# A retention slot in another order: states and transposes ahead of the diagonal products on TensorE, the plain copy ahead of the square on ScalarE

## The chip, the cores and the metric

One core of a Trainium2 chip runs the whole program. The metric is the device time of one execution in microseconds (us). Inputs and outputs are float32 in device memory. Three runs of the kernel before gave a median of 651.41 us. All work is in one launch; the five engines (TensorE, VectorE, ScalarE, GpSimd, SyncE) each run a stream of instructions in its own order and meet only at semaphores.

## What is computed

```python
xn = layernorm(x)                       # x: 8 sequences x 1024 tokens x 128
# retention, 16 heads of 8
Q, K, V = xn @ WQ.T, xn @ WK.T, xn @ WV.T      # per head
Q, K = xpos_rotate(Q), xpos_rotate(K)
QKD = (Q @ K.T) * decay_mask            # gamma_h ** (i - j) for i >= j, else 0
R = group_norm(QKD @ V, gamma, beta, 16)
s = R @ WO
# mixture of 8 experts, the best 2 per token
combine = softmax over the top 2 of (xn @ gate_w.T + gate_b)
g = silu(sum_e combine_e * (gelu(xn @ w1_e + b1_e) @ w2_e + b2_e))
out = x + s * g
```

## The kernel before

The 8192 tokens are 64 tiles of 128. The program has four stages, which overlap at their borders: layer norm with the gate's logits and the transposes of the normalised tokens; retention; the experts; the last sum. Beside the retention stage GpSimd scatters the normalised rows, by an indirect transfer for each tile and choice (128 in all, L425), to the place of their expert in device memory; the experts' stage reads them from there in 72 tiles of 256 rows.

**The retention stage** works on pairs of tiles: 32 pairs of 256 tokens, four to a sequence. Retention is computed in chunks of 64 tokens. In a chunk, scores of keys with queries are masked by the causal mask and multiplied with the values (the diagonal products, `within`); what comes from earlier chunks is a state of 8 by 8 numbers for each head, which the chunk's queries are multiplied with (`cross`). Each chunk adds a difference to the state: its keys times its values (`delta`, for even chunks and then for odd ones); VectorE scales and scans them into states. Decay and rotation are in the tables `cos` and `sin`, by which VectorE multiplies the projected queries and keys (`rotate`).

The stage is pipelined by hand over slots. In slot n, each engine works on several pairs at different steps, and every engine has the order of its slot written out in a function `slot`:

- TensorE: `variance(n)`, `scores(n+2)`, `within(n+1)`, `delta(n+3)` even and odd, `turn(n+3)` (four transposes of the rotated queries and keys), `cross(n+1)`, `project_qk(n+4)`, `through_wo(n)` (the product with WO), `project_v(n+4)`.
- ScalarE: the square root of the variance, `spread_v(n+2)`, `q_by_head(n+3)` (four copies of the transposed queries, each masked for one head of four, into `qz`), `square(n+1)`, `q_and_k(n+3)` (the plain copy of transposed queries and keys into `qk`), `r_out(n+1)`, the output of the retention into `s_all`, `v_out(n+4)`, and the load of the inputs of pair n+6.
- VectorE: reciprocal (n), `delta_out(n+3)`, `normed(n)`, `masked(n+2)` (four multiplications with the causal mask), `rotate(n+4)`, `states(n+3)`.

The banks of PSUM tie them together. The transposes and the value projection share bank BB: `project_v(n+4)` waits until both copies of pair n+3, `qz` and `qk`, have been taken from it. The two halves of `delta` and the projection of queries and keys share bank BA, which VectorE reads in `delta_out` and in `rotate`. `within` and `cross` add up in bank BR, from which `square` and `r_out` read. The copy `q_and_k(m)` also waits for `cross(m-2)`, since there are two buffers of `qk`; in slot n, with m = n+3, that is `cross(n+1)`, of the same slot. `delta` of the odd chunks waits for that of the even ones, by a semaphore. `delta` and `turn` both wait for the rotated rows `qf` and for the copied values.

Four slots with little work run inside the first stage, slots 0 to 3 are written out, and most of the rest is a loop with two slots in its body on TensorE and four on the others.

Of the kernel before, what the change touches and what calls it, by code (L numbers as in the profile page):

```python
# [88 lines left out]
def moe_retention(nc, x, WQ, WK, WV, WO, gamma, beta, gate_w, gate_b, w1, b1, w2, b2, tables, out, AT):  # L89
# [8 lines left out]
    def sem(n):  # L98
        if n not in sems:
            sems[n] = ctx.enter_context(nc.semaphore(n))  # L100
        return sems[n]
# [37 lines left out]
    with ctx:  # L139
# [327 lines left out]
        def _(eng):  # L467
# [15 lines left out]
            def q_and_k(m, par):  # L483

                eng.wait_ge(sem("turned"), m + 1)
                if due(m - 1):
                    eng.wait_ge(sem("retained"), m - 1)
                eng.activation(qk[:, par].rearrange("p k t -> p (k t)"), BB[:], ACT.Copy).then_inc(sem("qk_kept"), 1)  # L488

            def q_by_head(m, par):  # L490

                eng.wait_ge(sem("turned"), m + 1)
                for hh in range(4):
                    ins = eng.activation(qz[:, par, hh], BB[:, 0:2 * P], ACT.Identity, scale=T("hmask")[:, hh:hh + 1])  # L494
                ins.then_inc(sem("qz_kept"), 1)
# [35 lines left out]
            def slot(i, q):  # L531

                n = QPS * i + q
                rolled = not isinstance(n, int)
                last, mid, front = rolled or n >= 0, rolled or 0 <= n + 3 < NPAIR, rolled or n + 4 < NPAIR
                back = rolled or 0 <= n + 1 < NPAIR
                if last:
                    eng.wait_ge(sem("variances"), n + 1)
                    if due(n):
                        eng.wait_ge(sem("gn_rstd"), n)  # L540
                    eng.activation(stdv[:], BST[:, 0:2 * P], ACT.Sqrt, bias=T("eps")).then_inc(sem("gn_std"), 1)  # L541
                if rolled or 0 <= n + 2 < NPAIR:
                    spread_v(n + 2, q % 2)
                if mid:
                    q_by_head(n + 3, (q + 3) % 2)
                if back:
                    square(n + 1)
                if mid:
                    q_and_k(n + 3, (q + 3) % 2)
                if back:  # L550
                    r_out(n + 1, (q + 1) % 2)
                if last:
                    eng.wait_ge(sem("through_wo"), n + 1)
                    eng.activation(s_all[:, ds(2 * n, 2), :].rearrange("p a d -> p (a d)"), BST[:, 2 * P:4 * P], ACT.Copy).then_inc(sem("s_kept"), 1)
                if front:
                    v_out(n + 4, q % 2)
                    if rolled or n + 6 < NPAIR:
                        eng.dma_start(xin[:, q % 2], s_all[:, ds((n + 6) * 2, 2), :].rearrange("p a d -> p (a d)")).then_inc(sem(f"xn_T_in{q % 2}"), 16)
# [352 lines left out]
        def _(eng):  # L911
# [67 lines left out]
            def turn(m):  # L979

                eng.wait_ge(sem("rotated"), m + 1)
                eng.wait_ge(sem("v_kept"), m + 1)
                for w in range(2):
                    for a in range(2):
                        ins = eng.transpose(BB[:, w * 256 + a * P:w * 256 + (a + 1) * P], qf[:, a, w], ident)  # L985
                ins.then_inc(sem("turned"), 1)

            def scores(n, par):

                eng.wait_ge(sem("qz_kept"), n + 1)  # L990
                if due(n):
                    eng.wait_ge(sem("scores_masked"), 4 * n)
                for c in range(4):
                    t = slice(c * CH, c * CH + CH)
                    for pr in range(2):
                        for g in range(4):
                            f = slice(32 * g, 32 * g + 32)
                            ins = mm(BS[g][CH * pr:CH * pr + CH, c * 128:(c + 1) * 128], qk[f, par, 1, t], qz[f, par, pr::2, t], start=True, stop=True)  # L998
                ins.then_inc(sem("scores"), 1)
# [42 lines left out]
            def slot(i, p):  # L1042

                n = 2 * i + p
                rolled = not isinstance(n, int)
                last, mid, front = rolled or n >= 0, rolled or 0 <= n + 3 < NPAIR, rolled or n + 4 < NPAIR
                back = rolled or 0 <= n + 1 < NPAIR
                if last:
                    variance(n)
                if rolled or 0 <= n + 2 < NPAIR:  # L1050
                    scores(n + 2, p)
                if back:
                    within(n + 1, 1 - p)
                if mid:
                    delta(n + 3, 1 - p, 0)
                    delta(n + 3, 1 - p, 1)
                    turn(n + 3)
                if back:
                    cross(n + 1, 1 - p)
                if front:  # L1060
                    project_qk(p, n + 4, i + 3)
                if last:
                    through_wo(n)
                if front:
                    project_v(p, n + 4)
# [113 lines left out]
```

## Time and profile before

| | |
|---|---|
| median of 3 runs (lowest, highest) | 651.41 us (650.55, 653.56) |
| the profiled execution | 650.7 us, its span 648.4 us |
| TensorE, weight loads, VectorE, ScalarE, GpSimd busy | 83%, 72%, 67%, 51%, 51% |
| mean granted clock of TensorE | 0.928 |
| the chain of waits, by engine | TensorE 70%, ScalarE 8%, VectorE 8%, issue 7%, DMA 4% |

From the page, the span in 40 slices of 16.2 us:

```profile
PE   4877988799999999988599999999999999996000
DVE  6856679799999999999324454455554554553576
ACT  5743655566666666666245545545545445444121
POOL 6630051577777777750026656665666656655000
PEclk9985699899999999998789999999999999999555
```

A digit is the busy share of a slice in tenths; the last line is TensorE's granted clock in tenths. The retention slots run from about the third slice to the nineteenth (44 to 318 us), where VectorE (DVE) and TensorE (PE) both show nines. The experts follow to about 600 us, with TensorE full and VectorE half empty, and the last four slices are the final sum, bound by transfers. A busy share does not say what ends a wait; the rows further down do.

### The profile page before, as it was taken

The page shows a single profiled execution, that of the slowest core. Times are in us where ns is not written, and L with a number is a line of the kernel's source. Part 1 is how long each engine was busy: PE and PEld are TensorE (multiplying, and loading weights), DVE is VectorE, ACT ScalarE, POOL GpSimd, SP SyncE. Part 2 cuts the span into 40 slices and gives each one's busy share as a digit, 9 for nine tenths or more (in the row PEclk, how much of TensorE's full clock was granted, in tenths as well). Part 3 has the DMA queues.
Part 4 walks back from the last instruction along what each step waited for, and adds up shares of the span by engine and source line. Part 5 has one row for each costly group of instructions (what it writes and reads, how often), then busy time and mean ns, then how long its engine had stood idle before and what let it go on. Part 6 is the DMA issues. An engine that isn't in the chain of part 4 may idle for free.

```text
span 648.4 us, 24494 instructions
## 1 busy us (share of the span) xinstructions
PE 540.0 (83%) x8812; PEld 469.8 (72%) x8812; DVE 433.9 (67%) x1312; ACT 332.5 (51%) x897; POOL 330.8 (51%) x367
## 2 busy tenths in 40 slices
PE   4877988799999999988599999999999999996000
PEld 3766766677777777776489999999999999996000
DVE  6856679799999999999324454455554554553576
ACT  5743655566666666666245545545545445444121
POOL 6630051577777777750026656665666656655000
PEclk9985699899999999998789999999999999999555
DMA  8600013772222222223037777777777777771897
GB/s 231 225 10 17 11 52 104 221 206 70 70 70 71 67 70 79 71 77 134 9 108 258 240 232 252 247 244 258 245 234 254 246 235 252 240 241 38 238 309 230
DMA packets 101730, 104.86 MB, mean 162 GB/s; under 512 B 13862, under 2 KB 87089, under 8 KB 101568
## 3 DMA queue, kind: packets, MB, share of 16 engines
q1 hardware_dynamic: 88672, 83.41, 41.1%
q0 software_dynamic: 8704, 17.06, 8.1%
q10 hardware_dynamic: 4320, 3.93, 1.9%
q8 instruction: 21, 0.34, 0.2%
q14 instruction: 13, 0.11, 0.1%
HBM read 34.16 MB, written 24.44 MB: 90 GB/s over the span
## 4 chain that ended last, share of the span: by engine, by line
PE 70%; ACT 8%; DVE 8%; issue 7%; DMA 4%; SPq 1%; POOL 1%; ACTq 0%; DVEq 0%; POOLq 0%
PE bank L1132 20%; PE bank L1141 20%; PE bank L998 6%; PE bank L1014 5%; ACT qz L494 4%; DMA work<-y_d 4%; PE bank L976 3%; PE bank L959 3%; PE bank L1033 3%; PE bank L985 3%; PE bank L1122 3%; ACT qk L488 2%; PE bank L932 1%; DVE bst L650 1%; PE bank L950 1%
## 5 line engine op out<-in xcount | busy, mean ns | idle before, releaser
L445 POOL DMA_INDIRECT y_d<-work,yi x144 | 140.4, 975 | 150.9 <-DVE work L864 118.4
L425 POOL DMA_INDIRECT xs_d<-work,posu x128 | 123.5, 965 | 56.7 <-issue 38.7
L1132 PE MATMUL bank<-work 128*128 128x256 f32 x576 | 139.3, 385 | 2.8 <-ACT work L612 2.4
L1141 PE MATMUL bank<-work 128*128 128x128 f32 x1152 | 140.9, 276 | 0.5 <-DVE work L858 0.5
L1141 PEld LDWEIGHTS bank<-work 128*128 128x128 f32 x1152 | 134.9, 192 | 0.8 <-DVE work L858 0.7
L858 DVE TENSOR_TENSOR work<-bank,work 128x256 f32<-128x256 f32 x72 | 30.6, 425 | 132.3 <-PE bank L1141 132.3
L1132 PEld LDWEIGHTS bank<-work 128*128 128x128 f32 x576 | 105.6, 193 | 15.2 <-issue 2.6
L612 ACT ACTIVATE work<-bank,work 128x256 f32<-128x256 f32 x288 | 112.8, 481 | 0.4 <-PE bank L1132 0.4
L605 ACT ACTIVATE work<-bank 128x256 f32<-128x256 f32 x72 | 27.7, 384 | 138.2 <-PE bank L1122 138.2
L494 ACT ACTIVATE qz<-bank,tab 128x256 f32<-128x256 f32 x128 | 50.2, 475 | 73.0 <-PE bank L985 73.0
L740 DVE TENSOR_TENSOR xall<-bank,tab 128x512 f32<-128x512 f32 x128 | 78.9, 676 | 0.0
L724 DVE RECIPROCAL rstd<-stdv 128x256 f32<-128x256 f32 x32 | 55.4, 1730 | 10.0 <-ACT stdv L541 10.0
L950 PE MATMUL bank<-wqk,xin 128*128 128x256 f32 x128 | 39.1, 431 | 7.6 <-issue 3.0
L864 DVE TENSOR_TENSOR work<-work,weight 128x256 f32<-128x256 f32 x72 | 43.7, 607 | 2.5
L998 PE MATMUL bank<-qz,qk 32*64 32x128 f32 x2048 | 44.7, 299 | 0.7 <-DVE logits L667 0.7
L998 PEld LDWEIGHTS bank<-qz,qk 32*64 32x64 f32 x2048 | 35.9, 140 | 12.0 <-issue 11.2
L514 ACT ACTIVATE xall<-vpl 64x128 f32<-64x128 f32 x128 | 39.1, 305 | 1.3 <-ACT vpl L503 0.2
L1014 PE MATMUL bank<-xall 128*32 128x64 f32 x2048 | 38.4, 228 | 0.9 <-issue 0.9
L1014 PEld LDWEIGHTS bank<-xall 128*32 128x32 f32 x2048 | 32.9, 114 | 7.3 <-issue 7.2
L950 PEld LDWEIGHTS bank<-wqk,xin 128*128 128x128 f32 x128 | 23.1, 200 | 12.7 <-issue 7.8
L959 PE MATMUL bank<-wvc,xin 128*128 128x128 f32 x128 | 22.8, 303 | 10.9 <-ACT qk L488 10.9
L632 ACT ACTIVATE work<-work 128x512 f32<-128x512 f32 x16 | 10.1, 630 | 41.2 <-DVE work L884 41.2
(139 smaller groups left out, 793.2 us busy)
## 6 DMA issues: line engine op xcount, KB each, us to landing
work<-stagef SPq DMA_DIRECT2D x72, 578.0 KB, 3.5
work<-xs_d SPq DMA_DIRECT2D x72, 132.0 KB, 3.1
xall<-in_x SPq DMA_DIRECT2D x32, 256.0 KB, 3.6
work<-y_d SPq DMA_DIRECT2D x32, 256.0 KB, 4.2
out<-work SPq DMA_DIRECT2D x16, 256.0 KB, 3.3
xin<-s_all ACTq DMA_DIRECT2D x30, 128.0 KB, 2.0
y_d<-work,yi POOLq DMA_INDIRECT x144, 2.9
tab<-tables SPq DMA_DIRECT2D x1, 2242.0 KB, 10.4
```

Source lines behind the costliest of these rows:

```text
L425: eng.indirect_dma_start(xs_d, bass.IndirectOffsetOnAxis(ap=posu[:, t, k:k + 1], axis=0), xn[:, t, :], None).then_inc(sem(f"rows_sent{j % ...
L445: eng.indirect_dma_start(y_d, bass.IndirectOffsetOnAxis(ap=yi[:, b, s:s + 1], axis=0), yb[:, b, s, :], None, bounds_check=TOPK * TOK - 1, ...
L494: ins = eng.activation(qz[:, par, hh], BB[:, 0:2 * P], ACT.Identity, scale=T("hmask")[:, hh:hh + 1])
L612: eng.activation(hT[:, par, c], BS[c][:, par * ET:(par + 1) * ET], ACT.Gelu, bias=wb[:, b, FF + c:FF + c + 1]).then_inc(sem("hidden"), 1)
L724: eng.reciprocal(rstd[:], stdv[:]).then_inc(sem("gn_rstd"), 1)
L740: eng.tensor_tensor(prob[:, par, g].rearrange("p (b t) -> p b t", t=CH), BS[g][:].rearrange("p (b t) -> p b t", t=CH), causal, ALU.mult).t ...
L864: eng.tensor_tensor(yb[:, b], ya[:], weight[:, b].rearrange("p (s o) -> p s o", o=1).broadcast_to([P, ES, DM]), ALU.mult).then_inc(sem("we ...
L950: ins = mm(BA[:, a * 256:(a + 1) * 256], xin[:, par, a * P:(a + 1) * P], wqk[:].rearrange("p k d -> p (k d)"), start=True, stop=True)
L998: ins = mm(BS[g][CH * pr:CH * pr + CH, c * 128:(c + 1) * 128], qk[f, par, 1, t], qz[f, par, pr::2, t], start=True, stop=True)
L1014: mm(BR[f, t], vexp[:, par, c, g].rearrange("p u w -> p (u w)")[:, 16 * u:16 * u + 32], prob[:, par, g, o:o + CH], start=(c == 0 and u == ...
L1132: mm(BS[c][:, par * ET:(par + 1) * ET], wb[:, b, c * P:(c + 1) * P], xT[:, par], start=True, stop=True).then_inc(sem("layer1"), 1)
L1141: ins = mm(bank[:, s * DM:(s + 1) * DM], hT[:, par, c, s * P:(s + 1) * P], wb[:, b, W1W + c * DM:W1W + (c + 1) * DM], start=(c == 0), stop ...
```

## The change

In TensorE's slot, both halves of `delta` and the transposes move ahead of `within`, and the transposes stand between the two halves. In ScalarE's slot, `q_and_k` moves ahead of `square`. Line numbers after the edits fall by 2 (ScalarE's end, TensorE) or 3 (behind TensorE's slot).

```diff
--- before.py
+++ after.py
@@ -543,11 +543,9 @@
                     spread_v(n + 2, q % 2)
                 if mid:
                     q_by_head(n + 3, (q + 3) % 2)
+                    q_and_k(n + 3, (q + 3) % 2)
                 if back:
                     square(n + 1)
-                if mid:
-                    q_and_k(n + 3, (q + 3) % 2)
-                if back:
                     r_out(n + 1, (q + 1) % 2)
                 if last:
                     eng.wait_ge(sem("through_wo"), n + 1)
@@ -1049,13 +1047,12 @@
                     variance(n)
                 if rolled or 0 <= n + 2 < NPAIR:
                     scores(n + 2, p)
+                if mid:
+                    delta(n + 3, 1 - p, 0)
+                    turn(n + 3)
+                    delta(n + 3, 1 - p, 1)
                 if back:
                     within(n + 1, 1 - p)
-                if mid:
-                    delta(n + 3, 1 - p, 0)
-                    delta(n + 3, 1 - p, 1)
-                    turn(n + 3)
-                if back:
                     cross(n + 1, 1 - p)
                 if front:
                     project_qk(p, n + 4, i + 3)
```

TensorE, one slot of the loop, before (L976 is `delta`, eight products for each half, L985 the transposes, L1014 `within`, L1025 `cross`):

```order
L998 MATMUL bank<-qz,qk 64x128 x32
L1014 MATMUL bank<-xall 32x64 x32
L968 REGISTER_ALU
L976 MATMUL bank<-vpl,qf 32x32 x16
L985 MATMUL bank<-tab,qf 128x128 x4
L1025 MATMUL bank<-qk,sg 32x64 x16
```

and after the change (L974 is `delta`, L983 the transposes, L1012 `within`, L1023 `cross`):

```order
L996 MATMUL bank<-qz,qk 64x128 x32
L966 REGISTER_ALU
L974 MATMUL bank<-vpl,qf 32x32 x8
L983 MATMUL bank<-tab,qf 128x128 x4
L974 MATMUL bank<-vpl,qf 32x32 x8
L1012 MATMUL bank<-xall 32x64 x32
L1023 MATMUL bank<-qk,sg 32x64 x16
```

The 32 diagonal products went from ahead of the states and transposes to behind them, and the four transposes went in between the even and the odd states.

ScalarE, one slot of the loop, before (L494 the four copies by head, L529 the square, L488 the plain copy, L522 `r_out`):

```order
L494 ACTIVATE qz<-bank,tab 128x256 x4
L529 ACTIVATE sqr<-bank 128x256
L488 ACTIVATE qk<-bank 128x512
L522 ACTIVATE rsb<-bank 128x256
L554 ISA
L554 ACTIVATE s_all<-bank 128x256
```

and after the change:

```order
L494 ACTIVATE qz<-bank,tab 128x256 x4
L488 ACTIVATE qk<-bank 128x512
L529 ACTIVATE sqr<-bank 128x256
L522 ACTIVATE rsb<-bank 128x256
L552 ISA
L552 ACTIVATE s_all<-bank 128x256
```

Square and plain copy changed places; what stands around them is as before. VectorE, GpSimd and SyncE keep their order.

## Rows read from the trace of the kernel before

**Rows 1.** Stretches: length, busy TensorE, weight loads, VectorE, ScalarE, GpSimd, clock, DMA share, GB/s

```profile
120.00:160.00 40.00, 33.85 (x1036) 27.35 (x1028) 34.49 (x65) 23.71 (x68) 30.48 (x32) 1.00 0.63 180
160.00:200.00 40.00, 36.62 (x1160) 29.68 (x1158) 37.40 (x68) 25.21 (x73) 30.43 (x32) 1.00 0.22 73
```

**Rows 2.** The waits, 128 to 280 us: who for whom, us, times, longest

```profile
DVE dst L697 <- PE bank L976: 9.7, 20, 1.0
PE bank L959 <- ACT qk L488: 7.7, 20, 0.4
PE bank L976 <- PE bank L976: 5.1, 20, 0.5
```

**Rows 3.** Timeline: start, us, instruction, idle before; TensorE's variances opening slots 6, 26

```profile
128.08 0.67 PE L1033 MATMUL bank<-sqr,tab 128*128 128x256 f32 x2 [0.22 <-ACT s_all L554]
...
279.77 0.67 PE L1033 MATMUL bank<-sqr,tab 128*128 128x256 f32 x2
```

**Rows 4.** Timeline, TensorE, one steady slot

```profile
219.12 0.67 PE L1033 MATMUL bank<-sqr,tab 128*128 128x256 f32 x2
...
221.00 1.14 PE L1014 MATMUL bank<-xall 128*32 128x64 f32 x64
222.07 0.33 PE L976 MATMUL bank<-vpl,qf 64*32 64x32 f32 x16
222.68 0.33 PE L976 MATMUL bank<-vpl,qf 64*32 64x32 f32 x16 [0.29 <-PE bank L976]
222.94 0.66 PE L985 MATMUL bank<-tab,qf 128*128 128x128 f32 x4
223.53 0.69 PE L1025 MATMUL bank<-qk,sg 32*32 32x64 f32 x32
...
225.11 0.61 PE L1039 MATMUL bank<-wog,rnT 128*128 128x128 f32 x4
226.11 0.68 PE L959 MATMUL bank<-wvc,xin 128*128 128x128 f32 x4 [0.39 <-ACT qk L488]
```

**Rows 5.** Timeline, ScalarE, the same slot

```profile
223.63 1.57 ACT L494 ACTIVATE qz<-bank,tab 128x256 f32<-128x256 f32 x4 [2.08 <-PE bank L985]
...
225.34 0.62 ACT L488 ACTIVATE qk<-bank 128x512 f32<-128x512 f32 x1
...
226.08 0.43 ACT L554 ACTIVATE s_all<-bank 128x256 f32 x1
```

**Rows 6.** Timeline, VectorE, the same slot and the end of the one ahead

```profile
218.44 0.67 DVE L711 TENSOR_TENSOR t<-bank,tab 128x512 f32<-128x512 f32 x1
...
219.81 0.69 DVE L717 TENSOR_TENSOR qf<-t 128x512 f32<-128x512 f32 x1
...
220.84 1.72 DVE L724 RECIPROCAL rstd<-stdv 128x256 f32<-128x256 f32 x1
...
223.07 0.40 DVE L697 TENSOR_TENSOR dst<-bank,tab 128x128 f32<-128x128 f32 x1 [0.46 <-PE bank L976]
```

**Rows 7.** Timeline, VectorE, a slot without the scatter

```profile
290.38 1.73 DVE L724 RECIPROCAL rstd<-stdv 128x256 f32<-128x256 f32 x1
...
292.05 0.38 DVE L697 TENSOR_TENSOR dst<-bank,tab 128x128 f32<-128x128 f32 x1
...
297.37 1.73 DVE L724 RECIPROCAL rstd<-stdv 128x256 f32<-128x256 f32 x1
```

**Rows 8.** The waits, 40 to 128 us

```profile
PE bank L959 <- ACT qk L488: 3.0, 5, 1.2
PE bank L976 <- PE bank L976: 1.6, 9, 0.2
```

**Rows 9.** Timeline, TensorE, the slots' end and the experts' start

```profile
302.05 0.80 PE L1033 MATMUL bank<-sqr,tab 128*128 128x256 f32 x2 [1.60 <-ACT s_all L554]
...
318.11 0.69 PE L1122 MATMUL bank<-tab,work 128*128 128x128 f32 x2 [0.47 <-ACT s_all L554]
```

**Rows 10.** Timeline, SyncE's queue, the first read of scattered rows

```profile
287.18 0.37 SPq L295 DMA_DIRECT2D work<-xs_d  x1
```


## The prediction, made before the changed kernel was run

> **What bounds the kernel now.** I read the page first (busy shares, then the 40 slices), then TensorE's waits over the stretch in which retention slots repeat, then one slot row by row on TensorE, ScalarE and VectorE, and last the rows where the repetition ends.
>
> The edit touches only the retention slots, which lie between 44 and 318 us of the span. In their steady part no engine is at its limit by its own work: VectorE is busy 37.40 of 40 us, TensorE 36.62 and ScalarE 25.21, at granted clock 1.00 [rows 1]. From 128.08 to 279.77 us there are 20 slots, so a slot takes 151.69 / 20 = 7.58 us [rows 3]. In each of them three things wait [rows 2]: TensorE before the value projection (L959) for ScalarE's copy of queries and keys, 7.7 us in 20 slots = 0.39; TensorE before the odd-chunk states (L976) for its own even-chunk ones, 5.1 / 20 = 0.26; VectorE before it takes the states (L697), 9.7 / 20 = 0.49 (0.57 counted by start times, below).
>
> What holds all three is one ring. In rows 4 and 5 the reader is to follow it: the transposes (L985) end at 222.94 + 0.66 = 223.60, ScalarE starts its four head copies at 223.63, then squares, then starts the plain copy at 225.34 and ends it at 225.96; TensorE's value projection, which overwrites the bank that both copies read, starts at 226.11; behind it come variance, scores, the products within the chunks (L1014), even states, odd states, and the transposes again. Turned to durations: ScalarE 223.60 to 226.11 = 2.51, TensorE from the value projection to the end of the next transposes the other 5.07. TensorE has only L1025, L950 and L1039 to lay beside the 2.51 and they run out 0.39 too soon.
>
> **The change part by part.** No instruction is added or removed; queues on SP and POOL are untouched, and the load of the next inputs that ScalarE issues keeps its place at the slot's end.
>
> *Transposes and states ahead of the products within the chunks.* The products (1.07 us from L1014's start to L976's [rows 4]) leave the ring's 5.07 and stand behind the transposes. Between the transposes' end and the value projection TensorE now has odd states, L1014, L1025, L950 and L1039 instead of the last three: 1.07 + about 0.3 more cover, where 0.39 was lacking. The wait at L959 goes, 0.39. The wait of odd states for even ones goes too, since 0.59 us of transposes (222.94 to 223.53) stand between: 0.26 to 0.29.
>
> *The plain copy ahead of the square.* It saves the ring the square's share of 223.63 to 225.34. It has a cost: the copy's wait for the cross products of the slot (it overwrites what they read) used to be met before it was reached and now is real. With V the start of a slot's variance, from rows 4: even states take the place that the products within had, V + 1.88 (221.00 - 219.12); transposes 0.26 behind them (222.94 - 222.68), odd states 0.59 behind those (223.53 - 222.94) = V + 2.73, products within at V + 3.0 to 3.15, cross + 1.07 and at an end 0.69 later = V + 4.8 to 4.95. The head copies start at V + 2.8 + 0.03 and take at most the 1.71 to the old plain copy, so they are over at V + 4.5 and ScalarE waits some 0.4 for the cross products. The copy ends at V + 5.6, L1039 starts at V + 5.7 to 5.8 and the value projection at V + 6.3 to 6.4: 0.7 to spare. So the wait is free, and the price if that cover were gone is nothing until 0.7 is used up, and from there what is over in each slot.
>
> *What is late next.* Three limits lie close together.
> - TensorE itself: 7.58 - 0.39 - 0.29 = 6.90. The products within now follow the 16 short odd-state products instead of the 64 scores, so that up to 0.17 of their start may show: 6.90 to 7.07.
> - TensorE with ScalarE: the variance waits for L554, which reads L1039's result; L1039 starts at V + 5.7 to 5.8, lasts 0.61, L554 0.43, and from ScalarE's end to TensorE's start 0.15 pass (225.96 to 226.11 [rows 4, 5]): V + 6.9 to 7.05.
> - VectorE without its wait. Here the trace has a direct witness: after the steady part it waited for nothing, with a start-to-start of its reciprocal of 297.37 - 290.38 = 6.99 [rows 7]; from reciprocal to L697 that slot took 1.67 against 2.23 in the steady one [rows 6], and 7.58 - (2.23 - 1.67) = 7.02 gives the same.
> VectorE's turn from L711 to the rotated rows' end is 218.44 to 220.50 [rows 6]. Even states need these rows and now come 1.07 earlier: wanted at V + 1.88, and with VectorE as the pace they are ready at about V + 1.9 to 2.0. That is a wait of 0.1 that takes up TensorE's slack, not more.
> I take 7.08, a little over the largest mean: three limits within 0.1 rarely interlock without loss. Gain 0.50 a slot, 20 slots: 10.0 (bounds 7.00 and 7.30: 11.6 and 5.6).
>
> *Slots outside.* Before 128 us TensorE lost 3.0 us at L959 and 1.6 at L976 to the same two waits [rows 8]. Part of it comes back as a wait for VectorE, for the routing's own steps or for the half clock; I take half, 2.3 (0 to 4.6). At the end, slots 26 to 28 were already at VectorE's pace, save that the last variance waited 1.60 for L554 [rows 9], behind transposes that now come sooner: 0.3 more. After 302 us no transposes are left and nothing changes, except that a shorter idle may keep the clock up for one slot: 0.5 (0 to 1.5).
>
> *Is the gain kept?* The experts start on TensorE at 318.11 [rows 9], after the last retention output. Their rows come by GpSimd's scatter, over before the first read at 287.18 [rows 10]: about 31 us of room, where about 13 is wanted. Afterwards TensorE is the chain (lines 1132 and 1141 have 20% of the span each), and the 330 us to the end only move.
>
> A rule that speaks against this. GpSimd was busy 30.48 and 30.43 us with 32 sends in each 40, whether VectorE was busy 34.49 or 37.40 [rows 1], so a busier VectorE did not slow the scatter. The Trainium skill, page "SBUF — State Buffer", section "SBUF: two separate sides", says that GpSimd cannot write the descriptors of its transfers while VectorE holds the shared port pair. By that rule a VectorE with no gaps could stretch the scatter by the 7% that the slot shrinks, some 11 us; even then its 31 us of room would hold it, and the trace bears the rule out for these operations in no row, so it gets no term.
>
> Sum: 10.0 + 2.3 + 0.3 + 0.5 = 13.1 off the profiled execution's 650.7 us (span 648.4), which is 0.7 under the median 651.41. That gives 637.6 for an execution like the profiled one, and 638.0 for a median.
>
> **The rivals.**
> *TensorE becomes the bound and the gain is smaller.* Transposes fill the whole array while the state products use half its rows, and the change puts them between the two halves, so two borders of this sort are new (even states to transposes, odd states to products). For it: no row shows these borders. Against: the borders that the trace has, odd states to transposes and transposes to cross, took 0.26 and 0.59 from start to start without idle. At 0.15 to 0.2 each the slot would be 7.25 to 7.3: gain 5.6 to 6.6 and less before, about 643. The Trainium skill, page "TensorE: Matmul & The Clock Gate", section "Part 2: What happens when you issue a matmul", says that a weight load is pulled ahead of running products when their row groups don't conflict; the new borders do conflict, so that rule points to this rival.
>
> *The wait at L959 only changes its cause.* If the cross products ended so late that the plain copy held up the value projection, the slot would stay near 7.5. It needs 0.7 more than the rows give. Then about 649.
>
> *Slower.* One ring has grown: rotated rows, even states, transposes, odd states, products within, cross, key projection, rotation. The products within used to stand ahead of it and are now in it. Worked out: even states to cross 0.26 + 0.59 + 0.3 + 1.07 = 2.2, on to L1039 1.58 and a tail of L950 0.2, rotation 2.06, and 0.2 between engines: 6.25. It decides from 7.58, so it would need 1.35 more a slot, for instance if VectorE's masks (which stand ahead of the rotation in its queue) were started late by scores that now meet a waiting TensorE. At 0.25 over, 28 slots, 7 us: 658. Nothing in the rows puts it there.
>
> *More gain.* The pace of 7.00 holds, and the waits before 128 us go whole: about 634.
>
> **How the numbers follow.** Forecast (pace 7.0 to 7.15) 0.55; TensorE bound 0.25; same wait by another cause 0.07; slower 0.05; more gain 0.08. The likeliest gives 638.0. The range 633.5 to 644.5 leaves out what is near no change or slower, 0.12, and a little at the low end. Half a per cent, about 3.3 us, is what a measurement of this kernel can tell from no change: faster 0.88, same 0.07, slower 0.05.
>
> **What would show it.** In the steady part: variance starts 7.0 to 7.15 us apart; no idle ahead of the value projection for ScalarE's copy and none of the odd states for even ones; instead a short wait of the even states for VectorE's L717 or of the variance for ScalarE's L554; VectorE without idle at L697; ScalarE waiting about 0.4 before the plain copy, for the cross products. Experts' first transpose near 305. It would be wrong if the even states waited 0.5 or more, if transposes or products lengthened at the new borders, or if the experts' start were held by loads instead of by the last output.

## The result and the profile after

The changed kernel takes 628.34 us (median of 4 runs, 624.43 to 631.08) against 651.98 for the kernel before beside it (4 runs): a ratio of 0.963, 95% interval 0.957 to 0.970. The direction and the mechanism in the steady slots were as forecast; the size was not. The sum of the forecast was 13.1 us less, 23.6 came, and the time lies below the range's lower end of 633.5. A ratio is not the quotient of the two medians (for TensorE's order alone that would be 0.960), and it leaves out runs more than 1.5% above the fastest of their kernel, which are two of the four with the transposes behind both states.

The profiled execution of after took 624.43 us, with a span of 622.2. It is the fastest of the four, which matters below. Its chain of waits has another make-up than before:

```profile
PE 54%; DVE 27%; issue 9%; DMA 5%; ACT 2%; SPq 1%; POOL 1%; DVEq 0%; ACTq 0%; POOLq 0%
```

Before, TensorE had 70% of the chain, ScalarE 8% and VectorE 8%. Now VectorE (DVE) has 27%, and most of the steady part of the retention is on it. The page's view of the 40 slices says the same; each digit is a tenth of a slice:

```profile
PE   3866998999999999986899999999999999994000
DVE  6958889999999999994255544455554455542676
PEclk9998999999999999997899999999999999998555
```

One steady slot on TensorE, by the timeline of after (start, us, engine, line, what, and the idle ahead of it). It answers to [rows 4]:

```profile
198.24 0.67 PE L1031 MATMUL bank<-sqr,tab 128*128 128x256 f32 x2 [0.22 <-ACT s_all L552]
198.84 1.21 PE L996 MATMUL bank<-qz,qk 32*64 32x128 f32 x64
200.13 0.33 PE L974 MATMUL bank<-vpl,qf 64*32 64x32 f32 x16
200.39 0.66 PE L983 MATMUL bank<-tab,qf 128*128 128x128 f32 x4
200.98 0.33 PE L974 MATMUL bank<-vpl,qf 64*32 64x32 f32 x16
201.24 1.10 PE L1012 MATMUL bank<-xall 128*32 128x64 f32 x64
202.27 0.69 PE L1023 MATMUL bank<-qk,sg 32*32 32x64 f32 x32
202.89 1.13 PE L948 MATMUL bank<-wqk,xin 128*128 128x256 f32 x4
203.85 0.61 PE L1037 MATMUL bank<-wog,rnT 128*128 128x128 f32 x4
204.30 0.61 PE L957 MATMUL bank<-wvc,xin 128*128 128x128 f32 x4
205.13 0.67 PE L1031 MATMUL bank<-sqr,tab 128*128 128x256 f32 x2 [0.22 <-ACT s_all L552]
```

The reader is to see that both idle stretches of before are gone, the one ahead of the value projection (now L957) and the one ahead of the second half of the states (L974); that the two new borders, even states to transposes and odd states to the products within (L1012), take 0.26 us each from start to start; and that one wait of 0.22 is new, that of the variance for L552. VectorE shows what this slot is bound by (stretches: length, busy TensorE, weight loads, VectorE, ScalarE, GpSimd, clock, DMA share, GB/s), to be held against [rows 1]:

```profile
160.00:200.00 40.00, 37.96 (x1184) 30.92 (x1172) 39.80 (x78) 28.69 (x81) 30.24 (x33) 1.00 0.22 72
```

Where the 26.2 us between the two spans went, by the variance that opens a slot. Slot 6 opened at 128.08 and now opens at 114.77: 13.3. The 20 slots from there took 151.69 and take 139.39 (254.16 - 114.77), 6.97 each: 12.3. Slots 26 to 28 took 22.28 and take 21.27: 1.0. From slot 29 to the experts' first transpose 16.06 and 15.45: 0.6. What comes behind it is 1.0 longer. So half of the gain lies ahead of slot 6, where the forecast had 2.3. Slot 0 opens 3.8 us earlier (70.9 to 67.1) and takes 7.9 us instead of 11.6; slots 2 to 4 are 2.7 us shorter together, and slot 5 is 3.0 us shorter.

### The profile page after: what moved, and what is told of

Same layout as the page of the kernel before. It is cut to its first block, busy times and chain, and to the rows that moved or that the text cites. A ratio compares the mean times of both kernels' runs of the same rounds, so it can differ in the third digit from the quotient of the medians.

```text
span 622.2 us, 24489 instructions
## 1 busy us (share of the span) xinstructions
PE 521.4 (84%) x8812; PEld 455.7 (73%) x8812; DVE 430.2 (69%) x1312; ACT 337.0 (54%) x897; POOL 332.2 (53%) x367
## 4 chain that ended last, share of the span: by engine, by line
PE 54%; DVE 27%; issue 9%; DMA 5%; ACT 2%; SPq 1%; POOL 1%; DVEq 0%; ACTq 0%; POOLq 0%
PE bank L1129 21%; PE bank L1138 20%; DVE xall L738 9%; DMA work<-y_d 4%; DVE rstd L722 4%; PE bank L1119 3%; DVE t L713 3%; DVE t L709 2%; PE bank L1012 1%; DVE sg L703 1%; DVE bst L648 1%; PE bank L930 1%; PE bank L948 1%; PE bank L1031 1%; PE bank L996 1%
## 5 line engine op out<-in xcount | busy, mean ns | idle before, releaser
L425 POOL DMA_INDIRECT xs_d<-work,posu x128 | 124.9, 975 | 59.8 <-issue 38.7
L494 ACT ACTIVATE qz<-bank,tab 128x256 f32<-128x256 f32 x128 | 50.1, 474 | 20.6 <-PE bank L983 20.6
L948 PE MATMUL bank<-wqk,xin 128*128 128x256 f32 x128 | 37.2, 413 | 5.6 <-DVE dst L695 4.3
L996 PE MATMUL bank<-qz,qk 32*64 32x128 f32 x2048 | 39.7, 279 | 0.7 <-DVE logits L665 0.7
L996 PEld LDWEIGHTS bank<-qz,qk 32*64 32x64 f32 x2048 | 31.8, 130 | 11.1 <-issue 11.0
L1012 PE MATMUL bank<-xall 128*32 128x64 f32 x2048 | 36.9, 221 | 2.2 <-issue 2.1
L1012 PEld LDWEIGHTS bank<-xall 128*32 128x32 f32 x2048 | 31.0, 110 | 4.6 <-issue 3.4
L630 ACT ACTIVATE work<-work 128x512 f32<-128x512 f32 x16 | 10.1, 630 | 42.8 <-DVE work L882 42.8
L369 POOL TENSOR_SCALAR work<-xall,bmv,rstd 128x128 f32<-128x128 f32 x32 | 24.9, 789 | 10.1 <-issue 8.9
L488 ACT ACTIVATE qk<-bank 128x512 f32<-128x512 f32 x32 | 19.1, 598 | 19.7 <-PE bank L1023 19.7
```

Source lines behind the costliest of these rows:

```text
L425: eng.indirect_dma_start(xs_d, bass.IndirectOffsetOnAxis(ap=posu[:, t, k:k + 1], axis=0), xn[:, t, :], None).then_inc(sem(f"rows_sent{j % ...
L948: ins = mm(BA[:, a * 256:(a + 1) * 256], xin[:, par, a * P:(a + 1) * P], wqk[:].rearrange("p k d -> p (k d)"), start=True, stop=True)
L1012: mm(BR[f, t], vexp[:, par, c, g].rearrange("p u w -> p (u w)")[:, 16 * u:16 * u + 32], prob[:, par, g, o:o + CH], start=(c == 0 and u == ...
```

## The experiments

All times are medians, each beside runs of the kernel before on the same chip; a ratio is to those runs, whose medians lay between 648.91 and 651.98. Landmarks, in us, from the one profiled execution of each kernel: the start of slots 0, 1, 5 and 6, the mean of slots 6 to 25, and the experts' first transpose.

| kernel | slot 0 | slot 1 | slot 5 | slot 6 | mean slot | experts | time | ratio |
|---|---|---|---|---|---|---|---|---|
| before | 70.9 | 82.6 | 117.7 | 128.1 | 7.58 | 318.1 | 651.98 | 1 |
| changed kernel | 67.1 | 75.0 | 107.4 | 114.8 | 6.97 | 290.9 | 628.34 | 0.963 |
| TensorE's order alone | 68.6 | 76.5 | 108.3 | 115.1 | 6.97 | 290.5 | 624.33 | 0.963 |
| ScalarE's order alone | 70.9 | 80.3 | 114.6 | 126.1 | 7.62 | 316.3 | 648.30 | 0.996 |
| new order from slot 4 | 71.7 | 81.2 | 114.8 | 126.5 | 7.03 | 303.7 | 636.47 | 0.979 |
| new order before slot 4 | 67.0 | 74.6 | 107.7 | 120.8 | 7.67 | 311.3 | 644.37 | 0.987 |
| transposes behind both states | 67.5 | 76.5 | 108.8 | 121.8 | 7.26 | 304.7 | 635.18 | 0.970 |
| new order in slots -4 to -1 | 68.3 | 77.8 | 112.2 | 122.9 | 7.59 | 311.8 | 645.71 | 0.994 |
| before, 7 products added | 69.2 | 79.7 | 115.3 | 126.9 | 7.59 | 316.4 | 649.52 | 1.000 |
| changed, 7 products added | 68.0 | 76.2 | 111.0 | 123.1 | 7.02 | 301.3 | 634.21 | 0.978 |
| changed kernel again | 68.7 | 77.3 | 109.8 | 116.9 | 6.97 | 292.8 | 625.68 | 0.966 |
| changed, late staging | 67.4 | 76.1 | 108.2 | 115.3 | 6.96 | 290.7 | 623.60 | 0.961 |
| before, late staging | 71.0 | 80.7 | 114.7 | 122.1 | 7.59 | 312.4 | 646.89 | 0.997 |
| changed, late staging, WO first | 66.9 | 75.7 | 107.2 | 115.0 | 6.98 | 291.4 | 624.42 | 0.962 |
| changed, late staging, half reciprocal | 67.7 | 75.9 | 108.4 | 115.4 | 6.79 | 291.7 | 627.13 | 0.965 |
| the same, WO first | 67.9 | 75.8 | 107.0 | 116.3 | 6.63 | 288.4 | 623.43 | 0.959 |
| before, late staging, half reciprocal | 69.0 | 79.5 | 114.6 | 122.5 | 7.60 | 310.4 | 645.00 | 0.990 |

### Which of the two edits does it

TensorE's order alone leaves ScalarE as it was, in the order below; ScalarE's order alone is the other half:

```diff
                     q_by_head(n + 3, (q + 3) % 2)
                 if back:
                     square(n + 1)
                 if mid:
                     q_and_k(n + 3, (q + 3) % 2)
```

> TensorE in the new order, ScalarE in the old (square ahead of the plain copy). Ring theory: the square waits for the cross products and the plain copy stands behind it, 0.26 us later than in the changed kernel; the 0.7 us to spare covers it. Steady slot 6.95 to 7.05 us, the three or four microseconds' difference to the changed kernel at most: 626 to 632. Rival (the two edits need each other): the square now holds the plain copy and with it the value projection, steady slot 7.2 or more, over 635.

> ScalarE in the new order, TensorE in the old. Ring theory: the ring loses only the square's 0.26 us a slot, so the steady slot goes from 7.58 to about 7.32, with a wait of 0.13 left at the value projection; 20 slots give 5.2, so 644 to 647. Rival: the square does not delay the copy in effect, slot 7.5 and over, 650.

TensorE's order alone has the steady slot of the changed kernel to 0.01 us and the same ratio, so the new order on ScalarE adds nothing that these runs can tell. Its time came out a little under the 626 to 632 expected: three runs at 621.6 to 624.6 and one at 631.6. ScalarE's order alone was a miss: 7.62 us a slot, not 7.32. Its timeline says why; two rows of ScalarE, three of TensorE:

```profile
201.19 0.61 ACT L488 ACTIVATE qk<-bank 128x512 f32<-128x512 f32 x1
...
202.20 0.43 ACT L552 ACTIVATE s_all<-bank 128x256 f32 x1
...
199.06 0.66 PE L983 MATMUL bank<-tab,qf 128*128 128x128 f32 x4
...
201.95 0.68 PE L957 MATMUL bank<-wvc,xin 128*128 128x128 f32 x4
202.77 0.46 PE L1031 MATMUL bank<-sqr,tab 128*128 128x256 f32 x1
```

The plain copy was over earlier and the value projection started without idle, but the variance behind it then stood for L552, which ends at 202.63 in ScalarE's queue. From the transposes' end to the variance it is 199.72 to 202.77 = 3.05 us; in the kernel before it is 223.60 [rows 4] to 226.66, 3.06:

```profile
226.66 0.67 PE L1033 MATMUL bank<-sqr,tab 128*128 128x256 f32 x2
```

Whichever way the five ScalarE instructions are ordered, all of them stand between the transposes and the variance. The wait at the value projection had hidden that second ring, and the plain copy's place in it could save nothing.

### Where in the program the gain lies

The condition below is that of the new order from slot 4; for the other two kernels it is `not rolled and n < 4` and `not rolled and n < 0`. The old order stands behind `else`, cut here, and ScalarE's slot has the same condition.

```diff
+                if rolled or n >= 4:
+                    if mid:
+                        delta(n + 3, 1 - p, 0)
+                        turn(n + 3)
+                        delta(n + 3, 1 - p, 1)
+                    if back:
+                        within(n + 1, 1 - p)
+                        cross(n + 1, 1 - p)
+                else:
...
```

> New order in both engines from slot 4 on, the old order before. Theory A (13 us of the gain belong to the order of the slots before the loop: full clock there and fewer code waits): the half clock between 50 and 82 us stays, variance of slot 6 near 128, steady slot 6.97, time 637 to 640. Rival B (the early gain came by chance of the clock in that execution and is not tied to the order): slot 6 anywhere between 115 and 128, time near that of the changed kernel in some runs.

> New order only before slot 4, old order in the loop and behind it. Theory A: clock full from 58 us on, variance of slot 4 near 100 instead of 108, slot 6 at 115 to 120, steady slot 7.58, time 638 to 643. Rival B: slot 4 near 108 as before and 650.

> New order only in the four slots of the pipeline's start (-4 to -1), the old order from slot 0 on. If those slots decide whether the half clock comes (it fell at about 50 us before), clock 1.00 from 60 us on, slot 0 at about 67 and slot 1 at 75 instead of 71 and 83, time 641 to 646. If the clock depends on slots 0 and 1 themselves, slot 0 at 67 but the half clock from there as before, slot 1 near 79, time 646 to 650.

The new order from slot 4 on gives 0.979 and the new order before it 0.987; their product, 0.966, is about what both together give, so nearly all of it adds. Both early landmarks go with the order of the slots: with the old order slot 5 opened at 114.6 to 115.3 in five of six profiles (117.7 in that of before), with TensorE's new one at 107.0 to 109.8 in nine profiles, or 111.0 with products added. About 7 us of the 13.3 thus go with the order, about 3 are the longer course of that one execution of before, and 3 are slot 5, which comes further down. The longer course is slot 0 with 11.6 us instead of 9.4 to 9.7 in four other profiles of the old order, and slot 4 with 9.3 instead of 7.7 to 8.2 in all six others; in both the granted clock was lower than there. The kernel with the new order in slots -4 to -1 alone opened slot 0 at 68.3 but needed 9.6 us for it, where the old order needs 9.4 to 11.6 and the new one 7.6 to 9.0. So the order in the slots ahead lets slot 0 open earlier and makes it no shorter; how much its length gains by its own order and how much by the clock, the next section tells apart.

### The clock

The granted clock was at its lower level, 1.2 GHz, from 49.9 to 63.5 us and again from 70.4 to 80.6 in the profile of before, and at 2.4 GHz between; in that of after it was low only from 55.6 to 59.0. Columns as above, before:

```profile
50.00:55.00 5.00, 4.16 (x103) 3.40 (x103) 3.57 (x9) 0.58 (x2) 0.00 (x0) 0.50 0.00 0
...
75.00:80.00 5.00, 4.82 (x109) 3.80 (x100) 2.98 (x6) 1.96 (x6) 0.00 (x0) 0.50 0.01 3
```

I took it for the cause of the early gain and gave TensorE work where it idled. One of the three places; the products go into a free bank and are never read:

```diff
+                if not rolled and n == -2:
+                    keep_busy(3)
                 if front:
                     project_qk(p, n + 4, i + 3)
```

> The kernel before with 7 extra products of 128x256 on TensorE that nobody reads, laid where it waited: 2 ahead of the value projection of slot -3 (wait 1.21 us), 2 ahead of the last logits (1.23), 3 ahead of the key projection of slot -2 (1.90). It tests the clock by itself. If idle stretches at 46 to 58 us bring the half clock and the half clock costs some 7 us by slot 2: slot 2 at 86 to 88 instead of 92.7 and time 643 to 647, though work was added. If the clock fell for another reason: slot 2 at 93 or later, time 650 to 653.

> The changed kernel with the same 7 extra products. Its clock was at half only between 55 and 58 us, so at most 1 us is to be had; the runs of the changed kernel spread over 6.6 us (624.4 to 631.1). If that spread is whether the half clock comes, the runs of this kernel all lie at 623 to 626. If it has another cause (code waits between 100 and 115 us), they spread as before.

The added work bought no time, but this did not test the clock. In the kernel before with the products the granted clock was 1.00 from 50 to 60 us, and slot 0 opened at 69.2, 1.7 us earlier than the 70.9 of ScalarE's order alone, which has the old order on TensorE and had a clock of 0.55 there. Then the clock fell inside slot 0 instead (0.73 over that slot), slot 0 took 10.5 us, and slot 1 took 11.4 instead of 10.1, with a wait of 1.01 us put down to "issue". Slot 2 opened at 91.1 against 90.4.

What the clock costs in slot 0 can be read by setting the 17 profiles side by side. Length of slot 0 in us, by the granted clock over it:

| clock in slot 0 | old order on TensorE | new order on TensorE |
|---|---|---|
| 1.00 | no profile | 7.6 to 8.2 (six profiles) |
| 0.80 to 0.84 | 9.4 to 9.7 (four) | 8.7 to 9.0 (four) |
| 0.73 | 10.5 (two) | no profile |
| 0.59 | 11.6 (before) | no profile |

TensorE hardly waits in this slot, so its rows set the length. The same 64 score products of slot 0 in the two profiles of the changed kernel, the first at the higher level of the clock, the second at the lower:

```profile
67.74 1.21 PE L996 MATMUL bank<-qz,qk 32*64 32x128 f32 x64
...
69.80 2.01 PE L996 MATMUL bank<-qz,qk 32*64 32x128 f32 x64
```

So of the 3.7 us by which slot 0 is shorter in after, about 2 are the low clock of that one execution of before, 0.8 the step from 0.82 to 1.00 (8.7 to 7.9 us in the two profiles of the changed kernel), and 0.4 to 1.0 the order at an equal clock. Whether the new order also brings the higher clock is open: it had 1.00 in slot 0 in six profiles of ten, the old order in none of seven.

The changed kernel with added products had a clock of 1.00 from 30 to 80 us and missed its expectation by 8 to 11 us all the same. Its profile shows idle of another kind, 3.40 us in slot 5 and this in slot 2:

```profile
92.86 0.33 PE L1023 MATMUL bank<-qk,sg 32*32 32x64 f32 x3 [2.02 <-issue]
```

### A wait for code in slot 5

"issue" is idle time that no semaphore explains. On TensorE such waits stand mostly in the middle of a row of equal products, and in two profiles of the same kernel at the same instruction. In slot 5 they are the largest:

```profile
126.37 0.59 PE L950 MATMUL bank<-wqk,xin 128*128 128x256 f32 x2 [2.96 <-issue]
```

is before, with the staging of the experts' weights by SyncE begun at 116.03; the next row is after, where it began at 109.39:

```profile
113.06 0.59 PE L948 MATMUL bank<-wqk,xin 128*128 128x256 f32 x2 [0.47 <-issue]
```

and this is the new order before slot 4, where it began at 108.45:

```profile
118.30 1.01 PE L958 MATMUL bank<-wqk,xin 128*128 128x256 f32 x2 [5.15 <-issue]
```

In the eight profiles with a wait over 2 us there it ended 9.3 to 10.3 us behind the start of the staging, whatever the kernel. In the three of the changed order that had 0.5 or none, slot 5 had opened 1.8 to 2.0 us ahead of the staging's start; with 1.2 us ahead (transposes behind both states) the wait was 4.96. With 0.75 us ahead (new order before slot 4) it was 5.15. So I held the staging back; the line behind the added one is cut short:

```diff
             eng.wait_ge(sem("routed"), 1)
+            eng.wait_ge(sem("s_kept"), 9)
             eng.dma_start(stage[:, :, 0:FF], w1...)
```

> The changed kernel once more, beside the next three. Code theory: in slot 5 TensorE fetches the second half of the loop's code; if it asks before the weights' staging starts (at 109.39 in the first profile, slot 5 at 107.41) it waits about 0.5, if it asks later it is held until 9 to 10 us after the staging's start, 3 to 5 us more. Then runs fall in two groups, near 624 to 626 and near 630 to 632. Clock theory: the spread comes from the half clock ahead of slot 0 and is gradual.

> The changed kernel, with SyncE's staging of the experts' weights held until 9 pairs are through (about 135 us instead of 109). Code theory: no code wait over 1 us on TensorE in slot 5, all runs at 621 to 626, none near 631, variance of slot 6 at 113 to 116. Clock theory: the same spread as the changed kernel, 624 to 631.

> The kernel before, with the same hold. Code theory: its wait of 2.96 us in slot 5 (and 1.17 in slot 4, if that one has the same cause) goes, time 645.5 to 648 against 650 to 651. Rival (the waits come from the zeroing and the scatter, not the staging): 650 as before, with the wait still there.

The changed kernel has run 8 times by now: five between 622.5 and 626.1, three between 630.6 and 631.4, none between. With the late staging the runs are 622.7 to 625.2, and with the product with WO first as well 623.3 to 625.6: eight runs, none in the upper group. No run of the upper group was profiled, so that this wait makes it is inferred from the two gaps and from its absence here. The kernel before loses its wait in slot 5 too, the slot's 10.4 us became 7.3, and the median goes from 648.91 to 646.89. Its smaller waits in slots 3 and 4 (0.92 and 0.91) stay; they fall into the time in which rows are zeroed. Not every wait in slot 5 goes with the staging: in the two kernels with late staging and WO first it was 1.00 and 1.55 us, the latter with the half reciprocal.

That it is code can be read in the trace. Its DMA view lists packets of a kind `instruction`. In the profile of before there is none between 116 and 124 us, where the staging's packets come in, and this one between 124.0 and 125.1 (queue and kind: packets, MB, share of the 16 engines):

```profile
q8 instruction: 1, 0.02, 6.0%
```

It holds 16 KB, begins at 124.03 and ends at 125.09; TensorE goes on at 126.37, 1.28 us later. The 17 profiles have 41 waits of over 0.6 us put down to "issue" on TensorE between 60 and 135 us, and in all 41 the last 16 KB packet of that queue had ended 1.25 to 1.59 us before the wait was over. In the eight profiles with the long wait the packet begins 5.1 to 8.1 us behind the opening of slot 5, in the nine others 2.5 to 4.6. So a bulk load that starts ahead of it delays the code by some microseconds, and a slot 5 that comes early enough escapes it. Whether the packet stood in a queue or was asked for late is not seen. The cost does not end with the wait: with the new order from slot 4, slot 6 ran at a clock of 0.83 behind a wait of 3.92 us and took 8.1 us with no idle, where the changed kernel took 6.9.

### Which limit sets the new pace

The transposes behind both halves of the states instead of between them:

```diff
                     delta(n + 3, 1 - p, 0)
-                    turn(n + 3)
                     delta(n + 3, 1 - p, 1)
+                    turn(n + 3)
```

> As the changed kernel, but the transposes behind both halves of the states instead of between them (even, odd, transposes, products within). The wait of the odd states for the even ones comes back, 0.18 to 0.29 us a slot on TensorE. If TensorE has that much to spare against VectorE's pace, as the rows of after say (0.22 of wait for ScalarE's L552 and up to 0.2 for VectorE), the steady slot stays at 6.97 to 7.05 and the time within 2 us of the changed kernel. If TensorE is the pace together with ScalarE (ring variance to L1037 to L552 to variance), the slot goes to 7.15 to 7.25 and the time up by 4 to 6 us.

The slot is 7.26, the second of the two cases: the place between the halves is worth 0.29 us a slot. The four runs lie at 628.6, 632.0, 638.3 and 639.1; the profiled one, 638.3, has the wait of 4.96 us for code in slot 5, the others were not profiled. Then the product with WO ahead of the key projection, and VectorE relieved by half of its reciprocal. The second edit leaves out the reciprocal of the second tile, whose place that of the first takes; the lines are cut short:

```diff
-                if front:
-                    project_qk(p, n + 4, i + 3)
                 if last:
                     through_wo(n)
+                if front:
+                    project_qk(p, n + 4, i + 3)
```

```diff
-                eng.reciprocal(rstd[:], stdv[:])
+                eng.reciprocal(rstd[:, 0:P], stdv[:, 0:P])
```

> As the one with the late staging, and in TensorE's slot the product with WO ahead of the key projection, so that L552 is over earlier and the variance's wait of 0.22 us goes. If that ring sets the pace: slot 6.75 to 6.85, 4 us less, 618 to 621. If VectorE sets it (busy 39.8 of 40): slot stays at 6.97 and the 0.22 comes back as a wait of the even states for L715; same time within 1.5 us. It could be slower if the later key projection delays VectorE's L709: slot 7.1 and over.

> Late staging, and VectorE takes the reciprocal of only the first 128 of 256 columns and uses it for both tiles (so the second tile's normalisation is left out in part): 0.86 us less for VectorE in each slot. If VectorE's own time sets the pace of the changed kernel (busy 39.8 of 40), the slot falls to what comes next, the ring variance, L1037, L552, variance: 6.89 by the rows of slot 5 of after without its code wait (107.41 to 114.77 less 0.47). Time 1.5 to 3 us less than the late staging alone. If VectorE is not the pace: slot 6.96 to 6.98 and the same time.

> The same with the product with WO ahead of the key projection. If the ring over L552 is the second limit, it is now gone too and TensorE's own work is the pace, 6.5 to 6.7 us a slot: 20 slots give 5 to 9 us, time 614 to 619. If the three limits were not separate, the slot stays at 6.9 to 6.97.

> The kernel before with late staging and the half reciprocal. Ring theory of before: VectorE stands outside the ring, so 0.86 us less of it a slot changes nothing, slot 7.55 to 7.60, time as the late staging alone (646.9) within 1.5 us. If VectorE had a part in the pace of before, the slot falls below 7.5 and the time by 2 us or more.

The three limits come apart one by one. With WO first and VectorE whole the slot stays, 6.98, and the variance's wait becomes one of the even states for VectorE: VectorE's own time is 6.97 us a slot. With VectorE relieved it is 6.79, and the waits of that stretch name the ring over L553 (the old L552):

```profile
PEld bank L1033 <- issue: 5.8, 15, 0.4
...
PE bank L1033 <- ACT s_all L553: 3.4, 15, 0.2
```

With both it is 6.63, and TensorE waits for others once, 0.2 us, from 140 to 240 us: its own work. In the kernel before the half reciprocal leaves the slot at 7.60, so VectorE had no part in the old pace; only the last slots, where one reciprocal after the other is in the chain, are shorter, with the experts 2.1 us earlier. The ratio fell from 0.997 to 0.990, which is more than that gives, and the rest can't be placed.

The time did not follow the pace. Both changed kernels with the half reciprocal missed their expected times, and with 6.79 us a slot the kernel is no faster than with 6.97. Its timeline at the border to the experts:

```profile
282.43 1.22 PE L1039 MATMUL bank<-wog,rnT 128*128 128x128 f32 x4 [2.01 <-DVE rnT L731]
291.74 0.66 PE L1121 MATMUL bank<-tab,work 128*128 128x128 f32 x2 [8.10 <-DMA work<-xs_d]
```

The retention was over some 8 us before the first scattered rows were read back. The scatter had become the wall, and it had grown longer itself: its 128 sends ran from 112.0 to 283.2 us here, from 112.3 to 275.7 with the late staging alone. Rows of VectorE and of GpSimd in the kernel with the half reciprocal:

```profile
204.40 0.69 DVE L716 TENSOR_TENSOR qf<-t 128x512 f32<-128x512 f32 x1
...
203.20 0.96 POOL L426 DMA_INDIRECT xs_d<-work,posu  x1 [0.30 <-issue]
204.47 1.45 POOL L426 DMA_INDIRECT xs_d<-work,posu  x1 [0.30 <-issue]
206.22 0.95 POOL L426 DMA_INDIRECT xs_d<-work,posu  x1 [0.30 <-issue]
```

A send takes 0.96 us. One that begins within the first 0.5 us of VectorE's last product of the rotation (here L716, both inputs in SBUF) takes longer. In the 17 profiles 68 sends begin there, and 67 of them end 1.52 or 1.53 us behind the product's start, as if they had begun when it was over. Before and after have one such send each. With the half reciprocal there are 21, which add 9.2 us, and the last send ends 7.5 us later than with the late staging alone, nearly the whole wait of 8.10; with WO first as well 21, which add 5.9; with the transposes behind both states 10, which add 4.8. So it is not how busy VectorE is that stretches the scatter, but where in the slot the sends fall. In the changed kernel the first read is issued at 283.63 and the experts start at 290.88, so 7 us of cover are left where the kernel before had 31.

## Why the prediction was wrong

Point by point, in its own order.

- *The ring bounds the kernel before.* Right, but it was one of two. The half reciprocal in the kernel before left 7.60, and moving the products within out of the ring took the slot to 6.97. A second ring over L554, of the same length within 0.01 us, went unseen because its wait was covered.
- *The value projection's wait and that of the odd states go.* Right: neither is in the waits of after for the steady part.
- *The plain copy ahead of the square saves the square's 0.26.* The step failed in the kernel taken alone (7.62), and is worth nothing beside TensorE's order. The forecast's sum did not rest on it. Its cost was rightly read: ScalarE waits 10.8 us in 19 slots for the cross products, 0.57 each where 0.4 was written, and nobody waits for it.
- *Three limits within 0.1.* They were the right three, their sizes were not, and they lie 0.34 apart. VectorE 6.97 (6.99 to 7.02 forecast), the ring over L552 6.79 (6.9 to 7.05), TensorE 6.63 (6.90 to 7.07). TensorE's was mis-sized because part of a wait was counted as work: from L1039 to L959 I took 1.00 - 0.39 = 0.61, and it takes 0.45 where nothing is waited for (203.85 to 204.30); from there to the variance it was 0.55 to 0.6, and is 0.46 in the kernel with all limits but TensorE's taken off. With more room than I thought the limits did not interlock, and the 7.08 that I took for that was 0.11 too much: 2.3 us of the miss.
- *Slots outside, 2.3 us.* This is the step that failed, 11 us short in the profile. I summed the two named waits before 128 us and halved them. But the gain there is not the sum of two waits. It came to 13.3 us: slot 5 opened 10.3 us earlier, of which about 7 go with the order and about 3 with the low clock and the wait for code in slots 0 and 4 of the profiled execution of before, and slot 5 was 3.0 shorter. The waits for code in slots 4 and 5 fell from 1.17 and 2.96 to 0.67 and 0.47. The 10.4 us of slot 5, against a steady 7.6, stood in the trace with a cause that was not a semaphore, and I left it as a fixed cost. Ahead of slot 6 the half clock was named only as something that would take back a part of the gain; the kernel after had less of it.
- *The sum.* 13.1 off 651.41 is 638.3, not 638.0. It does not bear on the outcome.
- *End of the slots, 0.3 and 0.5.* Measured 1.0 and 0.6.
- *The gain is kept.* Right in this kernel: the experts' start moved by all of it. The room was mis-sized: the end of the scatter hardly moves with the slots (first read 287.18 to 283.63), so 27 of the 31 us are now used, and 7 are left with the 3.5 that the scatter came earlier.
- *A busier VectorE slows the scatter.* Not in this kernel: with VectorE busy 39.80 of 40 us GpSimd sent 33 times, and the 128 sends came 1.28 us apart on average instead of 1.27. But that the trace bears the rule out in no row was read too quickly: a send that begins beside the rotation's last product is held, once in before and once in after. The Trainium skill, page "SBUF — State Buffer", section "SBUF: two separate sides", has descriptors starved behind VectorE's hold on the shared ports. For that product the trace agrees, with sends of 1.45 us instead of 0.96; beside the reciprocal, the longest of VectorE's single operations, they keep their 0.96.
- *The rival at the new borders.* Not borne out: 0.26 us each from start to start, the same as odd states to transposes before. The Trainium skill, page "TensorE: Matmul & The Clock Gate", section "Part 2: What happens when you issue a matmul", has a weight load pulled ahead of running products when their row groups don't conflict or when it goes to the background weight buffer; the prediction used the first condition alone. No idle shows at these borders.
- *The slower rival*, the longer ring over rotated rows and products within, never came near deciding: VectorE waits for nothing in the steady part of after.

What stays open: whether the new order itself keeps the clock up in slot 0, and the 1.0 us that the stages behind the retention are longer in after. A part of the 13.3 us is chance: about 3 of them belong to the one execution of before that was profiled.

The kernel with late staging gives 623.60 (ratio 0.961, interval 0.958 to 0.963) against 625.68 for the changed kernel in the same round of runs, and its runs lie within 2.6 us instead of 8.9 (all eight of the changed kernel). The intervals of the two ratios overlap, so the narrower spread is the better reason to keep it. Taking work off VectorE pays only once the scatter ends earlier, by an earlier start or with its sends kept clear of the rotation's last product.

## What to carry to other kernels

When a ring of waits is broken, look for the ring just under it: a wait that ends last hides every other that would have ended a little earlier, and an edit that only reorders one engine's queue between the same two partners may save nothing, as here. A wait that the profile puts down to "issue" in a warm-up slot is not a fixed cost: it moves with what transfers run at that time, and a bulk load that nobody needs yet can be held back with one semaphore. When the order changes, look at the granted clock of both profiles slot by slot before the whole difference is put down to the order. Before counting a gain as kept, follow the next stage's inputs: what they depend on may be a queue that the change does not speed up.

## What the runs showed of the hardware

A wait for code on TensorE of up to 5.15 us ended 9.3 to 10.3 us behind the start of a bulk load, in eight profiles, and 1.25 to 1.59 us behind the end of a 16 KB instruction packet, in 41 waits of 41. An indirect send of GpSimd that began up to 0.5 us behind the start of a 128x512 float32 product on VectorE with both inputs in SBUF ended 1.52 or 1.53 us behind that start, 67 times of 68, and took up to 1.47 us instead of 0.96. The reciprocal of 128x128 float32 took 0.93 us and that of 128x256 1.73. The granted clock of TensorE from 30 to 60 us was 0.94 and 0.86 in two profiles of the same kernel; in slot 0, where TensorE hardly waits, a clock of 0.82 instead of 1.00 made the slot 0.8 us longer.
